# An order of its own for the three turns in which a four-stage pipeline fills

## The chip, the cores and the metric

One core of a Trainium2 chip runs the kernel. It has TensorE (PE; its weight loads are listed as PEld), VectorE (DVE), ScalarE (ACT), GpSimd (POOL) and SyncE (SP, here the issuer of DMAs), each of which takes its instructions in the order in which they were written; between engines only semaphores order the work. The metric is the device time of one execution in microseconds, and lower is better. TensorE has two clock levels, 2.4 and 1.2 GHz; the profile gives the granted level as a share, 1.00 or 0.50.

## What is computed

A decoder block over a batch of 16 sequences of 256 tokens, width 256. Cut to its three sublayers, each on a normalised input and with a residual:

```python
x = x + attn_block(layernorm(x))        # gated delta rule (16 heads of 16), then an MLP 256-1024-256 with gelu
x = x + cross_attention(layernorm(x), ctx_768)   # 16 heads, softmax over 256 context tokens
x = x + moe(layernorm(x))               # 8 experts; each takes its 512 best tokens of all 4096
```

The delta rule keeps a state S per head and walks over the tokens:

```python
S = S * g_t
S = S + b_t * outer(k_t, v_t - k_t @ S)
o_t = q_t @ S
```

## The kernel before

Phase 1 does the first two sublayers and the router for all sixteen batches; phase 2 picks each expert's tokens and runs the experts. Only phase 1 is touched.

Phase 1 cuts the work on one batch into four threads. Thread A normalises, makes q, k, v and the gates, and solves the 32x32 triangular systems of the delta rule in chunks of 32 tokens. Thread B carries the state through eight chunks, projects the result and runs the MLP. Thread X is the cross attention. Thread R finishes it and makes the router's shares. In a turn i, thread A works on batch i, B on batch i-1, X on i-2 and R on i-3. So there are 19 turns: turn 0 holds A alone, turn 1 A and B, turn 2 A, B and X, turns 3 to 15 all four, and turns 16 to 18 drain.

Within a turn every engine walks through one list, SCHEDULE, of (thread, stage, argument), and issues what it has to do for each entry, if the thread has a batch in this turn. The list thus sets how the threads interleave on each engine; inside a thread the order is given by the work. What follows uses these entries:

- A: "norm" and "h0" (two layer norms), "h1T" (transposes), "qkv" 0 and 1 (L1144, one per half of the tokens), "keys", "gates" 0 to 6, "khat", "decay", "kqT" 0 and 1 (transposes by PE, copied by ACT at L588), "scores" 0 to 3 (L1173; after 1 and 3 VectorE multiplies them, L896 and L897), "gC", "solve" 0 to 63 (L904 is the first instruction, L922 the last; in between ACT writes -A into T at L602, and VectorE does 60 small products and differences at L919 and L917), "apply" 0 to 3 (L1217, 64 matmuls each) and "turn" (transposes, whose copy by ACT at L617 ends the turn).
- B, c = 0 to 7: "u" c (L1241; with the read-out of the states at L1248 at c = 3 and 7), "s" c (L1275) and "state" c; then "own" and "out" (L1258), "oT" (transposes L1115, copy L640), "proj" (L1122; VectorE's sums at L951 and L952), "norm" 0 to 3 (L779 to L964), "h2T" (L970, transposes), and "mlp" 0 to 5: parts 0 to 3 are the first layer (L1310), 4 and 5 the second (L1317).
- X: "ctx", "kproj", "vproj", "h3T", "qproj" (projections), "split" of k and of q: ACT and VectorE split the 32-bit values in three parts (L1014 makes the last), SP sends them to DRAM (L457) and, when they are there, fetches them into the stacks k_stack and q_stack (L460). "s" 0 to 15 (L1366) needs both stacks whole, and VectorE takes the extreme of each head's scores (L1020); "nsplit" and "n" bring these into a form that TensorE can add; "t" 0 to 15, exponentials by ACT, "pv" 0 to 3, "oT" and "on".
- "warm" entries are pairs of matmuls without use (L1190) that TensorE does to keep its clock up. A "warm" of A is left out for the first batch.

`pipeline` runs the turns: `fixed(i)` unrolls one turn, and for engines other than TensorE a hardware loop runs turns 4 to 15; TensorE's turns are all unrolled.

Of the kernel before, what the change touches and what calls it, by code (L numbers as in the profile page):

```python
# [29 lines left out]
B, S, D = 16, 256, 256  # L30
# [77 lines left out]
def build(nc, ins, consts, out):  # L108
    table = nc.dram_tensor("token_table", (NT, ROW), F32).ap()
    with ExitStack() as outer:  # L110
        smax = outer.enter_context(nc.sbuf_tensor("smax", [P, NS, E, B], F32))
        con = outer.enter_context(nc.sbuf_tensor("con", [P, C_END], F32))
        chains = [outer.enter_context(nc.semaphore("chain_" + n))
                  for n in ("dve_A", "dve_B", "dve_X", "dve_R", "act", "pool")]
        with ExitStack() as ctx:
            phase1(nc, ctx, ins, consts, out, table, smax, con, chains)
        with ExitStack() as ctx:
            phase2(nc, ctx, ins, out, table, smax, con, chains)


def phase1(nc, ctx, ins, consts, out, table, smax, con, chains):
    def sb(name, shape, dt=F32):
        return ctx.enter_context(nc.sbuf_tensor(name, shape, dt))

    def sem(name):
        return ctx.enter_context(nc.semaphore(name))
# [20 lines left out]
    for name in ("attn_bo", "attn_ln1_g", "attn_ln1_b", "attn_ln2_g", "attn_ln2_b", "attn_b2",  # L147
# [15 lines left out]
    h0 = sb("h0", [P, NS, D])  # L163
    xsb = sb("xsb", [P, NS, D])
    h1 = sb("h1", [P, NS, D])
    h1T = sb("h1T", [P, KC, S])
# [14 lines left out]
    A = sb("A", [P, C, C])  # L181
# [18 lines left out]
    gC = sb("gC", [P, 2, NS, NJ])  # L200
# [11 lines left out]
    oT = sb("oT", [P, KC, S])  # L212
# [5 lines left out]
    oN, uB, h2T = U, U, oT  # L218
# [7 lines left out]
    h3T = sb("h3T", [P, KC, S])  # L226
# [41 lines left out]
    kn2, knorm, khat, gates, cX_ready, eX_ready, D_ready, Gm_ready, gam_ready = (  # L268
        sem(n) for n in ("kn2", "knorm", "khat", "gates", "cX_ready", "eX_ready", "D_ready",
                         "Gm_ready", "gam_ready"))  # L270
# [48 lines left out]
    at = 0  # L319
# [13 lines left out]
    for tile, name in ((xwk, "xattn_w_k"), (xwv, "xattn_w_v")):  # L333
# [47 lines left out]
    RING = ([("s", h) for h in range(H // 2 + 2)] + [("n", 0)] + [("s", h) for h in range(H // 2 + 2, H)]  # L381
            + [("t", 0), ("t", 1), ("n", 1)] + [("t", h) for h in range(2, H)])
    ring_banks = [psX[:, 0], psX[:, 1], psO[:, 0]]

    def ring_bank(kind, k):
        return ring_banks[RING.index((kind, k)) % len(ring_banks)]

    THREADS = "ABXR"
    DEPTH = len(THREADS)

    def pipeline(eng, stages, after=lambda: None, settle=lambda: None, looped=True):

        def turn(v_of, batch_of):
            for thread, stage, arg in SCHEDULE:
                n = THREADS.index(thread)
                if (thread, stage) in stages and n in v_of:
                    stages[thread, stage](v_of[n], batch_of[n], arg)
            after()

        def fixed(i):  # L400
            at = [n for n in range(DEPTH) if 0 <= i - n < B]
            turn({n: i - n + 1 for n in at}, {n: i - n for n in at})

        fixed(0)
        settle()
        for i in range(1, DEPTH):
            fixed(i)
        if looped:
            with eng.Fori(DEPTH, B) as i:
                turn({n: eng.snap(i - (n - 1)) for n in range(DEPTH)}, {n: i - n for n in range(DEPTH)})  # L410
        for i in range(B if looped else DEPTH, B + DEPTH - 1):
            fixed(i)

# [10 lines left out]
    def _(sp):  # L424
# [42 lines left out]
        def store_rows(v, b, _):  # L467
            sp.wait_ge(hx_ready, v)
            sp.dma_start(table_d[b], hx[:]).then_inc(hx_out, 16)

        pipeline(sp, {("A", "norm"): load_x, ("X", "ctx"): load_ctx, ("X", "split"): x_split, ("R", "proj"): store_x2,
                      ("R", "share"): store_rows})
        sp.wait_ge(x2_out, 16 * B)
# [5 lines left out]
    def _(pool):  # L479
# [26 lines left out]
        def hand(v, b, _):  # L506
# [8 lines left out]
            chain.clear()  # L515

        pipeline(pool, {("A", "kqT"): lambda v, b, n: sides(v, b, 0) if n else None, ("A", "hand"): hand})

    @block.scalar
    def _(act):  # L520
# [222 lines left out]
        def r_share(v, b, _):  # L743
            act.wait_ge(r_sub, v)
            fn(lg[:], lg[:], ACT.Exp).then_inc(r_exp, 1)

        pipeline(act, {
            ("A", "norm"): a_norm, ("A", "h0"): a_h0, ("A", "h1T"): a_h1T, ("A", "qkv"): a_qkv, ("A", "keys"): a_keys,
            ("A", "decay"): a_decay, ("A", "kqT"): a_kqT, ("A", "gC"): a_gC,
# [351 lines left out]
    def _(pe):  # L1101
# [243 lines left out]
        def ring_free(v, kind, k):  # L1345

            at = RING.index((kind, k)) - len(ring_banks)
            if at < 0:
# [4 lines left out]
                return  # L1353
            before, of = RING[at]
            if before == "s":
# [443 lines left out]
```

## Time and profile before

| | us |
|---|---|
| median of three runs | 1954.16 (1951.64 to 1961.92) |
| the profiled execution | 1950.57 |
| its span | 1948.7 |
| mean granted clock | 0.861 |
| busy: PE, DVE, ACT, POOL | 1582.6, 1291.3, 783.7, 203.8 |

The profiled execution's time lies 1.9 us above its span, which is what lies around the span; it is 3.6 us below the median. In the page's row of 40 slices (48.7 us each) TensorE is busy in tenths 4, 3, 6, 8, 8, 8, 9 in the first seven slices and 8 to 9 up to slice 33: the first turns are the thin ones of phase 1.

### The profile page before, as it was taken

How to read it: one execution, taken by the hardware profiler on the slowest of the kernel's cores; microseconds unless marked ns; L12 is line 12 of the kernel's file. 1: busy time of each engine (PE TensorE's matmuls, PEld its weight loads, DVE VectorE, ACT ScalarE, POOL GpSimd, SP SyncE). 2: the span in 40 equal slices, each digit the busy share in tenths (PEclk: the TensorE clock that was granted, in tenths of full speed). 3: DMA queues.
4: the chain of work that ended last, by engine and by line, in shares of the span. 5: the costliest groups of instructions: out<-in, count | busy, mean ns of one | idle time of the engine just before them, and what ended most of it. 6: DMA issues, size and time to landing. Idle time of an engine off the chain costs nothing. (4 is left out here: it accounts for less than half of the span.)

```text
span 1948.7 us, 49034 instructions
## 1 busy us (share of the span) xinstructions
PE 1582.6 (81%) x20412; PEld 1090.3 (56%) x20412; DVE 1291.3 (66%) x3349; ACT 783.7 (40%) x1706; POOL 203.8 (10%) x205
## 2 busy tenths in 40 slices
PE   4368889898898989888898989898989776219996
PEld 2246566656565656565666656565656453116664
DVE  3666968696969696969686878777877523582311
ACT  2125353545454544444444444444545252002221
POOL 2010101010101010000000000000000000014552
PEclk7569797989898989898988899898989797559998
DMA  4001211112121303030303030303030312702232
GB/s 135 8 5 35 37 47 36 47 36 52 31 58 25 66 17 66 17 67 16 70 13 78 5 81 2 81 2 81 2 76 2 76 32 40 212 9 48 45 52 24
DMA packets 74436, 89.17 MB, mean 46 GB/s; under 512 B 12784, under 2 KB 67600, under 8 KB 70032
## 3 DMA queue, kind: packets, MB, share of 16 engines
q1 hardware_dynamic: 67968, 76.97, 17.8%
q0 software_dynamic: 6144, 8.52, 2.8%
q8 instruction: 162, 2.65, 0.6%
q10 hardware_dynamic: 144, 0.88, 0.1%
q14 instruction: 18, 0.15, 0.0%
HBM read 61.04 MB, written 25.30 MB: 44 GB/s over the span
## 5 line engine op out<-in xcount | busy, mean ns | idle before, releaser
L919 DVE TENSOR_TENSOR tmp<-A,T 128x30 f32<-128x30 f32 (+14 forms) x480 | 162.7, 339 | 14.0
L917 DVE TENSOR_TENSOR T<-T,tmp 128x30 f32<-128x30 f32 (+14 forms) x480 | 162.6, 339 | 13.5
L1310 PE MATMUL psB<-oT,w 128*128 128x256 f32 x512 | 122.0, 388 | 19.0 <-ACT gel L659 18.3
L1020 DVE TENSOR_REDUCE nmax<-psX 128x2 f32<-128x512 f32 x176 | 116.4, 685 | 28.6 <-PE psX L1366 28.1
L1317 PE MATMUL psB<-w,gel 128*128 128x256 f32 x512 | 118.8, 385 | 4.4 <-ACT gel L659 4.4
L931 DVE TENSOR_TENSOR U<-U,psB 32x256 f32<-32x256 f32 x112 | 46.9, 418 | 104.3 <-PE psB L1241 102.9
L1310 PEld LDWEIGHTS psB<-oT,w 128*128 128x128 f32 x512 | 95.2, 193 | 37.2 <-ACT gel L659 24.3
L1317 PEld LDWEIGHTS psB<-w,gel 128*128 128x128 f32 x512 | 94.7, 190 | 24.2 <-ACT gel L659 12.0
L499 POOL TENSOR_TENSOR bg<-gt,gam 128x32 f32<-128x32 f32 x16 | 4.0, 253 | 993.4 <-DVE gam L882 993.4
L1698 DVE TENSOR_TENSOR y<-ps,bdn 128x256 f32<-128x256 f32 x32 | 13.4, 419 | 137.9 <-PE ps L1775 137.9
L1275 PE MATMUL psB<-U,Ke 32*128 32x128 f32 x448 | 89.6, 325 | 12.9 <-DVE U L931 11.6
L1144 PE MATMUL psA<-wqkv,h1T 128*128 128x512 f32 (+1 forms) x256 | 97.2, 524 | 1.8 <-ACT vbg L568 1.1
L1366 PE MATMUL psX<-k_stack,q_stack 128*128 128x256 bf16 x352 | 79.8, 333 | 14.9 <-DMA q_stack<-q_scratch 13.0
L1275 PEld LDWEIGHTS psB<-U,Ke 32*128 32x128 f32 x448 | 66.2, 209 | 45.3 <-DVE U L931 24.0
L710 ACT CAST nT<-psX 24x256 bf16<-24x256 f32 x32 | 11.6, 362 | 198.2 <-PE psX L1380 198.2
L1241 PE MATMUL psB<-St,WT 128*32 128x128 f32 x448 | 82.5, 314 | 6.7 <-DVE St L947 5.2
L979 DVE TENSOR_TENSOR x<-xu,psB 128x512 f32<-128x512 f32 x16 | 11.0, 687 | 102.1 <-PE psB L1317 102.1
L1598 ACT ACTIVATE mid<-ps,bup 128x512 f32<-128x512 f32 x40 | 27.5, 687 | 115.2 <-PE ps L1755 115.2
L1755 PE MATMUL ps<-tokT,wup 128*128 128x512 f32 x160 | 72.3, 608 | 1.2 <-ACT tokT L1591 1.2
L1771 PE MATMUL ps<-wdn,mid 128*128 128x256 f32 x320 | 71.2, 382 | 1.2 <-ACT mid L1602 1.1
L1190 PE MATMUL psA<-ident 128*128 128x512 bf16 x210 | 71.7, 470 | 0.3 <-ACT gC L595 0.3
L1173 PE MATMUL psA<-KQT 32*32 32x64 f32 x4096 | 67.1, 275 | 5.5 <-DVE GT L897 1.5
(302 smaller groups left out, 3885.1 us busy)
## 6 DMA issues: line engine op xcount, KB each, us to landing
q_stack<-q_scratch SPq DMA_DIRECT2D x128, 128.0 KB, 5.1
k_stack<-k_scratch SPq DMA_DIRECT2D x32, 384.0 KB, 5.2
k_scratch<-k_parts SPq DMA_DIRECT2D x96, 64.0 KB
q_scratch<-q_parts SPq DMA_DIRECT2D x96, 64.0 KB
wdn<-in_L_ffn_W_down SPq DMA_DIRECT2D x8, 640.0 KB
token_table<-hx SPq DMA_DIRECT2D x16, 264.0 KB, 2.2
xt<-in_x SPq DMA_DIRECT2D x16, 256.0 KB, 3.2
k_stack<-k_scratch SPq DMA_DIRECT2D x16, 256.0 KB, 6.2
```

The lines of the kernel that those rows point to most:

```text
L917: ca.note(TT(T[:, s + 1:C, 0:m], T[:, s + 1:C, 0:m], t3, ALU.subtract))
L919: ca.note(TT(t3, A[:, s + 1:C, s:s + 1].broadcast_to([P, n, m]), T[:, s:s + 1, 0:m].broadcast_to([P, n, m]), ALU.mult))
L1020: nc.vector.tensor_reduce(nmax[:, half, :, k], ring_bank("s", h).rearrange("p (t s) -> p t s", s=S), AX.X, ALU.min).then_inc(max_ready, 1)
L1144: last = mm(psA[:, bank, 0:hi - lo], h1T[:, c, n * P:(n + 1) * P], wqkv[:, c, lo:hi], start=(c == 0), stop=(c == KC - 1))
L1190: mm(bank.rearrange("p (k t) -> p k t", t=P), ident16[:], ident16[:].unsqueeze(1).broadcast_to([P, NQ, P]), start=True, stop=True)
L1241: last = mm(psB[own, 0, hg * P:(hg + 1) * P], WT[:, n, hg, own], St[:, c % RS, hg, :], start=True, stop=True)
L1275: last = mm(psB[:, 0, D + hg * P:D + (hg + 1) * P], Ke[own, n, hg * P:(hg + 1) * P], values[own, n, hg * P:(hg + 1) * P], start=True, stop ...
L1310: last = mm(psB[:, part % 2, m * S:(m + 1) * S], w1[:, c, fc * P:(fc + 1) * P], h2T[:, c, :], start=(c == 0), stop=(c == KC - 1))
L1317: last = mm(psB[:, 0, n * D:(n + 1) * D], gel[:, fc, n * P:(n + 1) * P], w2[:, fc, :], start=(fc == 0), stop=(fc == NF - 1))
L1366: last = mm(ring_bank("s", h)[:, t * S:(t + 1) * S], stack["q"][:, h, t * P:(t + 1) * P], stack["k"][:, h, :], start=True, stop=True)
L1755: last = mm(ps[:, 2 + k % 4, :], wup[:, e // GRP, c, k * P:(k + 1) * P], tokT[:, e % 2, c, :], start=(c == 0), stop=(c == KC - 1))
L1771: mm(ps[:, 6 + r // 2, r % 2 * D:(r % 2 + 1) * D], mid[:, k, r * P:(r + 1) * P], wdn[:, e, k, :], start=(k == 0 and r % 2 == 0), stop=False)
```

## The change

A second list, FILL, holds the same stages as SCHEDULE in another interleaving. Turns 0, 1 and 2 use it; turn 3, the loop and the draining turns keep SCHEDULE. Each thread's own order is the same in both lists. Of the "warm" entries, FILL has five of A for seven, and six of X for three.

```diff
+    FILL = [
+        ("A", "norm", 0), ("X", "norm", 0), ("B", "u", 0), ("X", "norm", 1), ("X", "ctx", 0), ("A", "norm", 1),
+        ("A", "norm", 2), ("B", "s", 0), ("A", "h0", 0), ("B", "state", 0), ("A", "h0", 1), ("X", "kproj", 0),
+        ("A", "h0", 2), ("A", "h0", 3), ("A", "warm", (0, 1)), ("B", "u", 1), ("A", "warm", (0, 2)),
+        ("A", "warm", (0, 3)), ("A", "h1T", 0), ("A", "streams", 0), ("A", "streams", 1), ("B", "s", 1),
+        ("X", "norm", 2), ("B", "state", 1), ("R", "onT", 0), ("X", "split", ("k", 0)),
+        ("X", "split", ("k", 1)), ("A", "qkv", 0), ("B", "u", 2), ("B", "s", 2), ("X", "vproj", 0),
+        ("B", "state", 2), ("A", "qkv", 1), ("B", "u", 3), ("X", "h3T", 0), ("A", "keys", 0), ("B", "s", 3),
+        ("X", "qproj", 0), ("A", "gates", 0), ("A", "khat", 0), ("B", "state", 3), ("A", "gates", 1),
+        ("A", "gates", 2), ("B", "u", 4), ("X", "split", ("q", 0)), ("X", "split", ("q", 1)), ("B", "s", 4),
+        ("B", "own", 0), ("B", "own", 1), ("B", "state", 4), ("A", "gates", 3), ("B", "u", 5),
+        ("A", "gates", 4), ("A", "gates", 5), ("A", "khat", 1), ("A", "khat", 2), ("X", "bias", 0),
+        ("A", "gates", 6), ("A", "decay", 0), ("A", "warm", (2, 2)), ("R", "proj", 0), ("A", "warm", (2, 4)),
+        ("B", "s", 5), ("B", "state", 5), ("A", "kqT", 0), ("A", "decay", 1), ("R", "norm", 0), ("B", "u", 6),
+        ("A", "kqT", 1), ("B", "s", 6), ("B", "state", 6), ("A", "scores", 0), ("B", "u", 7), ("B", "out", 0),
+        ("B", "out", 1), ("X", "s", 0), ("X", "warm", 1), ("X", "s", 1), ("X", "s", 2), ("X", "warm", 3),
...
+        ("A", "scores", 1), ("X", "nsplit", (0, 3)), ("B", "proj", 0), ("B", "norm", 0), ("X", "warm", 9),
+        ("B", "norm", 1), ("A", "scores", 2), ("X", "s", 9), ("X", "n", 0), ("X", "s", 10), ("X", "warm", 11),
+        ("X", "s", 11), ("X", "s", 12), ("X", "warm", 13), ("X", "s", 13), ("X", "s", 14), ("X", "s", 15),
+        ("B", "norm", 2), ("A", "scores", 3), ("X", "t", 0), ("X", "nsplit", (1, 0)), ("X", "nsplit", (1, 1)),
...
+        ("X", "t", 3), ("X", "t", 4), ("A", "gC", 0), ("A", "solve", 0), ("R", "norm", 1), ("A", "solve", 1),
+        ("X", "pv", 0), ("X", "t", 5), ("X", "t", 6), ("B", "norm", 3), ("X", "t", 7), ("B", "h2T", 0),
+        ("A", "solve", 2), ("A", "solve", 3), ("A", "solve", 4), ("B", "mlp", 0), ("A", "solve", 5),
...
+        ("A", "solve", 62), ("A", "solve", 63), ("B", "mlp", 5), ("X", "t", 12), ("X", "pv", 2), ("X", "t", 13),
+        ("X", "t", 14), ("R", "share", 0), ("X", "t", 15), ("X", "pv", 3), ("X", "oT", 1), ("A", "apply", 0),
+        ("X", "on", 0), ("A", "apply", 1), ("A", "apply", 2), ("A", "apply", 3), ("A", "turn", 0)]
...
-        def turn(v_of, batch_of):
-            for thread, stage, arg in SCHEDULE:
+        def turn(order, v_of, batch_of):
+            for thread, stage, arg in order:
...
-            turn({n: i - n + 1 for n in at}, {n: i - n for n in at})
+            order = FILL if i < DEPTH - 1 else SCHEDULE
+            turn(order, {n: i - n + 1 for n in at}, {n: i - n for n in at})
```

In SCHEDULE, "solve" 0 comes after "scores" 3 and "gC" too, but ahead of "out" 0, "oT", "proj" and all of B's "norm"; X's "h3T", "qproj" and the split of q come ahead of "qkv" 0 and 1 or between them; of X's "s", eleven come ahead of the solve; and "mlp" 5 comes between "apply" 1 and "apply" 2.

## Rows read from the trace of the kernel before

**Rows 1.** Windows: turns 1 and 2; length, busy times (instructions), clock, DMA share, GB/s

```profile
83.40:170.00 86.60, 65.52 (x1000) 46.95 (x1000) 56.03 (x140) 27.17 (x61) 6.40 (x8) 0.73 0.02 7
170.00:263.00 93.00, 82.29 (x1193) 55.77 (x1191) 69.68 (x169) 43.35 (x95) 6.40 (x8) 0.89 0.20 38
```

**Rows 2.** Timeline of ACT (start, duration, line, tiles): the copies that end turns 1, 2

```profile
170.09 0.59 ACT L617 COPY WT<-psA 128x512 f32<-128x512 f32 x1 [1.19 <-PE psA L1228]
...
263.12 0.59 ACT L617 COPY WT<-psA 128x512 f32<-128x512 f32 x1 [1.28 <-PE psA L1228]
```

**Rows 3.** Timeline of DVE: first and last instruction of the solve, turns 0 and 1

```profile
46.73 1.92 DVE L904 STREAM_TRANSPOSE A<-T 128x1024 f32<-128x1024 f32 x1
...
73.23 1.91 DVE L922 STREAM_TRANSPOSE Gm<-T 128x1024 f32<-128x1024 f32 x1
...
125.34 1.92 DVE L904 STREAM_TRANSPOSE A<-T 128x1024 f32<-128x1024 f32 x1
...
159.87 1.94 DVE L922 STREAM_TRANSPOSE Gm<-T 128x1024 f32<-128x1024 f32 x1
```

**Rows 4.** Timeline of DVE: its wait in the solve (turn 0), B's passes (turn 1)

```profile
51.16 0.09 DVE L911 MEMSET T<- 128x32 f32 x1 [1.25 <-ACT T L602]
...
141.67 0.87 DVE L961 SCALAR_TENSOR_TENSOR h<-U,mvB,row_attn_ln_g 128x256 f32<-128x256 f32 x2
...
142.47 0.68 DVE L964 TENSOR_TENSOR xu<-xu,row_attn_b 128x512 f32<-128x512 f32 x1
```

**Rows 5.** Windows: turn 1 from "gates" on, and on to B's projection

```profile
104.70:109.80 5.10, 1.67 (x21) 0.91 (x11) 4.82 (x14) 0.62 (x3) 0.00 (x0) 0.98 0.01 3
109.80:137.00 27.20, 23.91 (x457) 17.44 (x455) 15.83 (x33) 7.39 (x12) 4.11 (x5) 0.50 0.01 3
```

**Rows 6.** Timeline of turn 1: scores, own parts, warm pair, transposes, projection and its sum

```profile
115.56 2.49 PE L1173 MATMUL psA<-KQT 32*32 32x64 f32 x128
...
127.09 1.91 PE L1258 MATMUL psB<-U,Pm 32*32 32x16 f32 x128
...
129.35 1.03 PE L1190 MATMUL psA<-ident 128*128 128x512 bf16 x2 [0.35 <-ACT gC L595]
...
131.72 1.11 PE L1115 MATMUL psB<-con,U 128*128 128x128 f32 x4 [0.49 <-ACT U L636]
...
133.51 2.07 PE L1122 MATMUL psB<-wo,oT 128*128 128x256 f32 x4 [0.68 <-ACT oT L640]
...
137.21 0.69 DVE L951 TENSOR_TENSOR U<-h0B,psB 128x512 f32<-128x512 f32 x1 [1.88 <-PE psB L1122]
```

**Rows 7.** "apply" in turn 0 (timeline, then its window) and its second half in turn 1

```profile
75.28 2.57 PE L1217 MATMUL psA<-rhs,Gm 32*32 32x32 f32 x173 [26.74 <-DVE Gm L922]
79.39 1.38 PE L1217 MATMUL psA<-rhs,Gm 32*32 32x32 f32 x83 [1.53 <-issue]
...
75.20:83.50 8.30, 5.95 (x265) 5.38 (x265) 0.76 (x4) 1.29 (x4) 0.00 (x0) 0.50 0.02 4
...
166.87 1.35 PE L1217 MATMUL psA<-rhs,Gm 32*32 32x32 f32 x128
```

**Rows 8.** Timeline: last split of q and first scores of X, turns 2 and 17

```profile
190.94 0.68 DVE L1014 TENSOR_TENSOR q_parts<-q_rem,q_parts 128x512 bf16<-128x512 f32 x1
...
209.09 1.03 PE L1366 MATMUL psX<-k_stack,q_stack 128*128 128x256 bf16 x4
...
1607.41 0.69 DVE L1014 TENSOR_TENSOR q_parts<-q_rem,q_parts 128x512 bf16<-128x512 f32 x1 [0.68 <-ACT q_parts L689]
...
1623.29 1.04 PE L1366 MATMUL psX<-k_stack,q_stack 128*128 128x256 bf16 x4 [9.32 <-DMA q_stack<-q_scratch]
```

**Rows 9.** Timeline of PE: one "qkv" in turn 0 and in turn 2

```profile
15.34 5.68 PE L1144 MATMUL psA<-wqkv,h1T 128*128 128x512 f32 x8 [0.68 <-ACT h1T L561]
...
184.35 2.95 PE L1144 MATMUL psA<-wqkv,h1T 128*128 128x512 f32 x8
```

**Rows 10.** Timeline of DVE, turn 2: two of the sixteen reductions of X

```profile
209.97 1.29 DVE L1020 TENSOR_REDUCE nmax<-psX 128x2 f32<-128x512 f32 x2
```

More of the change, by code:

```diff
@@ L409, in pipeline @@
             with eng.Fori(DEPTH, B) as i:
-                turn({n: eng.snap(i - (n - 1)) for n in range(DEPTH)}, {n: i - n for n in range(DEPTH)})
+                turn(SCHEDULE, {n: eng.snap(i - (n - 1)) for n in range(DEPTH)}, {n: i - n for n in range(DEPTH)})
         for i in range(B if looped else DEPTH, B + DEPTH - 1):
```

17 rows, old and new, of the table FILL are left out of this document.

## The prediction, made before the changed kernel was run

> **What bounds the kernel now.** I read the row of 40 slices first: phase 1 is thin at its beginning and even after it. Then I found the ends of the turns by the copy that closes each [rows 2] and laid a window over each turn that the change reaches [rows 1]. Turn 0 holds thread A alone, and A's own order is the same in both lists, so turn 0 keeps its time. Turns 1 and 2, 86.6 and 93.0 us, are all that can change. That is 180 us of 1950.57, and a change of 0.5% (9.8 us, about what a measurement of this kernel can tell from no change) would have to be 5% of them.
>
> In neither turn does an engine work throughout: in turn 1 VectorE is busy 56.0 of 86.6 and TensorE 65.5; in turn 2 they are busy 69.7 and 82.3 of 93.0 [rows 1]. So the end of a turn is set by a chain across engines, and this chain runs through A: gates, transposes, scores, then the solve on VectorE, then "apply" and "turn". In turn 0, with nothing in between, the solve takes 28.4 us (46.73 to 75.14); in turn 1 it takes 36.5 (125.34 to 161.81) [rows 3]. The 8.1 us between the two are B's work on VectorE and VectorE's wait for B's projection, 1.88 of it in one piece [rows 6]. That is the reserve in turn 1. Behind the solve the tail lasts 8.3 us, from 161.81 to 170.09 [rows 2, 3].
>
> **Turn 1, part by part.** FILL takes "out", "oT", "proj" and "norm" 0 to 2 out of the solve and puts them in front of it, between the scores. It brings B's states forward so that this can be. I take the begin of the scores as unchanged, at 115.56 [rows 6]: one step of B ("u" and "s" 2) less stands ahead of "qkv" 0, one round trip of B more ("state" 4, "u" 5) among the gates, and I allow 1.5 us either way.
>
> From there the new chain, with the low clock level that this stretch has now (granted 0.50 from 109.8 to 137.0 [rows 5]), goes: half the first scores 1.25; the last "u" with its read-out, which I take like the own parts, 1.9; the own parts 1.9; ACT's copy 0.6; transposes 1.1; the other half of the scores 1.25; the projection from 133.51 to 137.21, 3.7; VectorE's two sums 1.3 (passes like the 0.69 there, started 0.6 apart); statistics 1.0 (an estimate, one and a half such passes); two products with the scores 1.3 [all rows 6; ACT's copy is an estimate by the passes of 0.59 in rows 2]. Together 15.3, so the solve starts at 130.9, 5.5 later than now.
>
> At the high level TensorE's terms, 11.1, shrink by the ratio of "qkv" in turn 0 and turn 2, 5.68 to 2.95 [rows 9], to 5.8, and the solve starts at 125.6. Which level? Now TensorE works 1.67 of the 5.1 us before the clock falls [rows 5]. FILL moves "u" 5, "s" 5 and two warm pairs into this hole, which may hold the clock or not; no row tells.
>
> In the solve there remain B's "norm" 3 (0.87 and 0.68) and "h2T" (0.87 again), less the 1.25 us in which VectorE waits for ACT anyway [rows 4]: 1.2 us over turn 0's 28.4. The solve then ends 29.6 after its start: at 160.5 (low) or 155.2 (high), now 161.8.
>
> The tail. Now "mlp" 5 stands between the halves of "apply". FILL puts it ahead, and one would subtract it: first half 1.35, then the second half, copies and transposes from 166.87 to 170.09, makes 4.6 for 8.3 [rows 2, 7]. But turn 0 has just this tail without an MLP in it, and it too takes 8.3 (from 75.14 to the end of its window, 83.4): TensorE comes out of idleness, the granted clock is 0.50, and after 173 of 256 small matmuls it stands 1.53 us with nothing to wait for [rows 1, 3, 7]. In the new turn 1 the MLP ends early, so TensorE again idles before "apply". I take turn 0's 8.3, and 4.6 as the other bound. The Trainium skill's page "TensorE: Matmul & The Clock Gate", Part 1, says that the low level is the default and that activity lifts it; by that rule the earlier MLP gives its gain back through the clock. Turn 0's granted 0.50 agrees, and a rule-free reading would have given 4.6.
>
> Turn 1 ends at 168.8 (low), 163.5 (high), or 159.8 (high, short tail), for 170.1: -1.3, -6.6 or -10.3. I take -4, midway between the first two.
>
> **Turn 2, part by part.** Here X comes in, and FILL is not kind to it. Its query projection stood ahead of both "qkv"; now both come first, 2 x 2.95 [rows 9]. The split of q ended at 191.62, 21.5 after the turn's begin; I put it at 27.4. Its parts go through DRAM. Turn 17 shows the whole trip bare: split done at 1608.10, first scores at 1623.29 after a wait of 9.32 for the stack, so 15.2 [rows 8]. X's scores can begin at 42.6, for 39.0 now (209.09). SP's queue holds only these transfers here and the next loads behind them, which nobody awaits yet. If TensorE is late instead, because B's last "s", "u" and the own parts now stand ahead (about 5, by the low-level terms of turn 1), it is 44.
>
> Then VectorE is the bound up to the solve, since all of X's reductions now stand ahead of it (eleven do now): 0.4 to the first; 16 reductions started 0.6 apart, 9.6 [rows 10]; two pairs of products with the scores 2.6; B's sums 1.3 and statistics 1.0; eight small steps of "nsplit" at an estimated 0.2, 1.6. Sum 16.5. The solve starts at 59.1 to 60.5 and ends, 29.6 later, at 88.7 to 90.1. The tail has "on" in it (8 transposes, twice the 4 of rows 6 at the high level, about 1.1): 4.6 + 1.1 = 5.7, or turn 0's 8.3. The turn lasts 94.4 to 98.4, now 93.0: +1.4 to +5.4. TensorE works almost to the end of this solve, so the clock should be high and only the gap of 1.53 may come; I take +3.
>
> **Edits that I cost at little.** If turn 1's tail runs low, so does turn 2's begin, and "kproj", ahead of A's second norm on ACT's queue, takes up to 1.9 more (by the ratio of rows 9): +1. The warm pairs are two fewer in turn 1 and one more in turn 2; they stand where TensorE waits for ACT or VectorE, and uncovered a pair is worth 1.0 at the low level [rows 6]. GpSimd's "hand" waits for B's sum and moves ahead of the solve with it; it is free there. Turn 3 begins from the same state but for X's and B's last sums, which come earlier; I give it 0, with 1 either way.
>
> **The sum.** -4 + 3 + 1 + 0 = 0. On the profiled execution that is 1950.6; the median of the runs shown is 3.6 above it, and I forecast the median: 1954.
>
> **Rivals.**
> 1. The reserve comes whole: clock high in turn 1, short tail, turn 2 at its lower bound, turn 3 a little earlier: -10.3 + 1.4 - 1 = -10, so 1944. For it: the hole of rows 5 is filled. Against it: turn 0's tail. Chance 0.10.
> 2. Slower. The clock stays low through turn 2's head (over the whole turn it is 0.89 now [rows 1]). The key, value and query projections and both "qkv" then all stand ahead of the split of q on TensorE's queue: 3 x 1.9 + 2 x 2.7 = 11.1 (by rows 9). With -1.3 and +3 from above this makes +13, so 1967. It decides only if the low level lasts beyond the second "qkv"; lifted at the first, it costs 1.9, which is in my sum. The page on the clock gate, by its Part 1, would lift it there, as the work is dense. Chance 0.08.
> 3. In turn 2 TensorE, not VectorE, ends last in the solve's stretch: X's last "t" and "pv" now stand behind "mlp" 5. Late by some 3 us, total +3, so 1957. Chance 0.12.
>
> My forecast has 0.70. That FILL isn't reached can be excluded: it is chosen by the turn's number when the kernel is built.
>
> **Range and chances.** The bounds of the parts give -7 to +8; the median of three runs itself has moved between 1951.6 and 1961.9. I take 1946 to 1962. Faster by over 0.5%: 0.10 (rival 1). Slower: 0.08 (rival 2). Within: 0.82.
>
> **What would show it.** Right: turn 1 shorter by 1 to 7, turn 2 longer by 1 to 5, the solve of turn 1 near 29.6, that of turn 2 starting near 59 after its begin; VectorE or TensorE waiting for q_stack or for X's first scores at about 42; a tail of about 8 in turn 1 at granted 0.50. Wrong: a high clock from 110 to 130; a tail below 6; a solve in turn 2 starting before 55; a change in the turns from 4 on.

## The result and the profile after

| | before | after |
|---|---|---|
| median, run side by side | 1952.03 (1944.04 to 1961.92, 20 runs) | 1963.97 (1958.02 to 1971.53, 20 runs) |
| the profiled execution, its span | 1950.57, 1948.7 | 1968.83, 1967.0 |
| turn 1 | 86.6 | 86.1 |
| turn 2 | 93.0 | 104.5 |
| turn 3 | 97.9 | 100.1 |
| turns 4 to 15 together | 1145.6 | 1149.0 |
| all that follows | 442.1 | 444.5 |

After over before is 1.006, with a 95% interval of 1.0046 to 1.0074: slower by 0.6%. I had forecast 1954 in a range of 1946 to 1962, and within 0.5%. The turns in the table run from one closing copy to the next [rows 2]. Of the 18.3 us between the two spans, turn 2 holds 11.4.

The windows over turns 1 and 2 of the changed kernel (columns as in [rows 1], which they answer):

```profile
82.80:168.90 86.10, 67.34 (x996) 49.42 (x997) 55.02 (x140) 27.36 (x61) 6.32 (x8) 0.68 0.03 7
168.90:273.40 104.50, 87.10 (x1196) 59.08 (x1195) 70.89 (x172) 43.83 (x96) 6.31 (x8) 0.86 0.18 34
```

VectorE does what it did in turn 2 (70.9 for 69.7 us), in 11.5 us more. The next four lines cut turn 2 at the split of q and at the solve: first the kernel before, up to its solve's start at 220.06, then the changed one, up to 234.26.

```profile
170.10:190.70 20.60, 18.03 (x94) 11.62 (x93) 10.45 (x29) 12.41 (x32) 0.00 (x0) 1.00 0.32 71
190.70:220.10 29.40, 24.79 (x490) 16.52 (x489) 25.02 (x54) 7.62 (x21) 4.11 (x5) 0.71 0.40 67
```

```profile
168.90:190.70 21.80, 18.91 (x94) 12.16 (x93) 11.17 (x29) 12.47 (x37) 0.00 (x0) 0.97 0.28 64
190.70:234.30 43.60, 34.13 (x645) 22.09 (x644) 29.26 (x66) 9.96 (x21) 6.31 (x8) 0.73 0.28 47
```

Ahead of the solve VectorE is idle for 50.0 - 10.45 - 25.02 = 14.5 us before, and for 65.4 - 11.17 - 29.26 = 25.0 us after: 10.5 us more, nearly the whole loss. The longest idle pieces stand in the waits of VectorE in the second of these windows (who waits at which line, for whom; total, times, longest):

```profile
DVE nmax L1064 <- PE psX L1410: 6.5, 4, 5.2
DVE U L975 <- PE psB L1285: 4.0, 3, 1.7
DVE dSm L983 <- PE psB L1319: 1.5, 1, 1.5
```

The kernel before has hardly any wait for X's scores in its second window:

```profile
DVE nmax L1020 <- PE psX L1366: 0.3, 1, 0.3
```

VectorE waits for X's first scores. Why these come late, the timeline of TensorE shows. First come A's transposes, of the kernel before (29.2 us after its turn's begin) and of the changed one (33.3), then what stands ahead of X's scores in the changed one:

```profile
199.32 1.97 PE L1155 MATMUL psA<-con,kqP 128*128 128x128 f32 x8 [2.29 <-DVE kqP L870]
```

```profile
202.15 1.10 PE L1199 MATMUL psA<-con,kqP 128*128 128x128 f32 x8 [0.91 <-DVE kqP L914]
...
212.04 1.36 PE L1302 MATMUL psB<-U,Pm 32*32 32x16 f32 x84
215.48 0.83 PE L1302 MATMUL psB<-U,Pm 32*32 32x16 f32 x44 [2.08 <-issue]
216.24 0.61 PE L1410 MATMUL psX<-k_stack,q_stack 128*128 128x256 bf16 x2
```

X's first scores, at 216.24, wait for no transfer. They stand behind B's own parts, and in the middle of these TensorE stops for 2.08 us though nothing that the profile shows holds it. Most of this runs at the low clock. The windows from 204 on (A's scores begin at 209.1):

```profile
204.00:213.00 9.00, 8.05 (x172) 6.24 (x176) 4.74 (x10) 3.42 (x5) 4.03 (x5) 0.50 1.02 145
213.00:217.00 4.00, 1.92 (x75) 1.44 (x68) 0.12 (x1) 0.58 (x1) 0.00 (x0) 0.50 0.05 11
217.00:221.00 4.00, 4.00 (x15) 2.06 (x14) 3.00 (x5) 0.00 (x0) 0.00 (x0) 0.50 0.00 0
```

The kernel before has 0.50 in this part of its turn 2 too, from 197 to 210.

The lines that answer to [rows 2, 3]: the copies that end turns 1 and 2, then the first and last instructions of the two solves.

```profile
168.90 0.59 ACT L661 COPY WT<-psA 128x512 f32<-128x512 f32 x1 [2.06 <-PE psA L1272]
...
273.37 0.58 ACT L661 COPY WT<-psA 128x512 f32<-128x512 f32 x1 [2.72 <-PE psA L1272]
```

```profile
130.91 1.93 DVE L948 STREAM_TRANSPOSE A<-T 128x1024 f32<-128x1024 f32 x1
...
158.46 1.90 DVE L966 STREAM_TRANSPOSE Gm<-T 128x1024 f32<-128x1024 f32 x1
...
234.26 1.92 DVE L948 STREAM_TRANSPOSE A<-T 128x1024 f32<-128x1024 f32 x1
...
262.96 1.98 DVE L966 STREAM_TRANSPOSE Gm<-T 128x1024 f32<-128x1024 f32 x1
```

In what follows, "at 47.3" in turn 2 means 47.3 us after that turn's begin (168.90 here). So X's first scores come at 47.3, the solve starts at 65.4 and ends at 96.0, and the tail takes 8.4. Before, these were 39.0, 50.0, 84.5 and 8.5: the solve starts 15.4 us later and is 3.9 shorter.

### The profile page after: what moved, and what is told of

Same layout as the page of the kernel before. It is cut to its first block and busy times, and to the rows that moved or that the text cites. A ratio compares the mean times of both kernels' runs of the same rounds, so it can differ in the third digit from the quotient of the medians.

```text
span 1967.0 us, 49031 instructions
## 1 busy us (share of the span) xinstructions
PE 1593.5 (81%) x20410; PEld 1098.7 (56%) x20410; DVE 1290.3 (66%) x3349; ACT 784.2 (40%) x1706; POOL 203.5 (10%) x205
## 3 DMA queue, kind: packets, MB, share of 16 engines
q8 instruction: 162, 2.65, 0.5%
## 5 line engine op out<-in xcount | busy, mean ns | idle before, releaser
L975 DVE TENSOR_TENSOR U<-U,psB 32x256 f32<-32x256 f32 x112 | 46.9, 418 | 106.3 <-PE psB L1285 104.8
L1410 PE MATMUL psX<-k_stack,q_stack 128*128 128x256 bf16 x352 | 78.4, 329 | 14.1 <-DMA q_stack<-q_scratch 12.3
L1261 PE MATMUL psA<-rhs,Gm 32*32 32x32 f32 x4096 | 46.1, 199 | 36.5 <-DVE Gm L966 30.9
L1285 PEld LDWEIGHTS psB<-St,WT 128*32 128x32 f32 x448 | 45.6, 123 | 47.2 <-issue 29.7
```

The lines of the kernel that those rows point to most:

```text
L975: TT(U[own, n, :], U0[own, n, :], psB[own, 0, 0:D], ALU.subtract).then_inc(U_ready if c < STEPS - 1 else U_last, 1)
L1285: last = mm(psB[own, 0, hg * P:(hg + 1) * P], WT[:, n, hg, own], St[:, c % RS, hg, :], start=True, stop=True)
L1410: last = mm(ring_bank("s", h)[:, t * S:(t + 1) * S], stack["q"][:, h, t * P:(t + 1) * P], stack["k"][:, h, :], start=True, stop=True)
```

## Experiments: which turn

FILL in one turn alone:

```diff
-            order = FILL if i < DEPTH - 1 else SCHEDULE
+            order = FILL if i == 1 else SCHEDULE
```

> FILL in turn 1 alone; turns 0 and 2 keep SCHEDULE. The changed kernel's turns were 86.1 (turn 1; 86.6 before) and 104.5 (turn 2; 93.0 before). Theory (the loss is turn 2's order): turn 1 lasts 86.1, turn 2 93 to 94, turn 3 97.9, the whole is within 3 us of the kernel before. Rival (turn 1's new order hands turn 2 something late: states, clock, buffers): turn 2 stays over 100 and the whole is 8 or more slower.

Measured: turns 1 to 3 at 84.9, 94.9 and 94.0; 1950.23 for 1951.6, ratio 0.999 (0.9969 to 1.0011). The same for turn 2:

```diff
-            order = FILL if i < DEPTH - 1 else SCHEDULE
+            order = FILL if i == 2 else SCHEDULE
```

> FILL in turn 2 alone. Theory (the loss is turn 2's order): turn 1 86.6, turn 2 104 to 105 with its solve starting 65 us after the turn's begin, turn 3 99 to 100, whole 11 to 14 us slower than the kernel before. Rival (turn 1 brings it): turn 2 below 97 and the whole within 4 us. The turns from 4 on were 0.3 us each longer in the changed kernel; if that is no effect of the order they are 95.5 here.

Measured: turns 1 to 3 at 86.6, 106.1 and 97.7; ratio 1.0058 (1.0035 to 1.0081). So turn 2's order alone makes the loss, and turn 1's new order neither gains nor costs what can be told. Turn 3 is not touched: 97.7 here, 94.0 in the run above, 97.9 before. It moves by some 4 us between kernels that leave it alone. So do the others: in the traces that keep its order turn 1 lasts 84.6 to 89.7, and turn 2 lasts 93.0 to 95.7. A difference of 3 us in one turn of one trace tells little.

## Experiments: what in turn 2

X's query path back in its old place, and with it, in the lines left out, the split of k and "vproj" (FILL in turn 2 alone, here and in what follows, unless said; `moved` puts entries ahead of another one):

```diff
+    FILL = moved(FILL, [("X", "norm", 2)], ("A", "h0", 3))
...
+    FILL = moved(FILL, [("X", "h3T", 0)], ("A", "h1T", 0))
+    FILL = moved(FILL, [("X", "qproj", 0)], ("A", "streams", 1))
+    FILL = moved(FILL, [("X", "split", ("q", 0)), ("X", "split", ("q", 1))], ("A", "qkv", 1))
```

> FILL in turn 2 alone, with X's third norm, its transposes, query projection and both splits back in their places ahead of qkv 1. In the changed kernel, counted from turn 2's begin: split of q done at 28.0, first transposes of A's keys at 33.3, X's first scores at 47.3, solve start at 65.4, turn 104.5. Theory Q (the query path behind both qkv is half of the loss, for it holds up the split and with it A's gates): split at 21.5, transposes at 29.2, X's first scores at 43, solve start at 61, turn 100. Theory O (what stands ahead of X's scores on TensorE: B's last read-out and own parts): transposes earlier, but X's first scores not before 46 and the turn over 102.

Measured: the split is done at 23.1, but the transposes of A's keys begin at 35.2, later than before the move, X's first scores at 46.9, the solve at 65.1; the turn lasts 105.1. Theory Q alone is out. Why the transposes come later was not tested; "qkv" 1 now comes later for A, and B's chunks still stand among A's gates.

B's last read-out and own parts put behind X's first scores:

```diff
+    FILL = moved(FILL, [("B", "u", 7)], ("X", "s", 4))
+    FILL = moved(FILL, [("B", "out", 0)], ("X", "s", 7))
+    FILL = moved(FILL, [("B", "out", 1)], ("X", "s", 8))
+    FILL = moved(FILL, [("B", "oT", 0)], ("A", "scores", 1))
```

> FILL in turn 2 alone, with B's last read-out (u 7) put behind four of X's scores, the own parts behind seven and eight, and B's transposes behind that; X's query path stays late. Theory O: X's first scores start when the stack has landed, 43.2 after the turn's begin, for 47.3; VectorE waits 4 us less ahead of the solve, solve start 61, turn 100. Theory Q alone (the late split): X's first scores stay at 47 or the solve start stays at 65, turn 104. Third possibility: X's scores come earlier but B's chain (own parts, transposes, projection, sums) now ends last ahead of the solve; then solve start 63 to 66 with VectorE waiting for B's projection.

Measured: turn 103.1. X's first scores now wait for the stack and start at 43.3, as expected, but the solve starts at 64.7. TensorE's and VectorE's timelines:

```profile
213.50 0.61 PE L1419 MATMUL psX<-k_stack,q_stack 128*128 128x256 bf16 x2 [2.03 <-DMA q_stack<-q_scratch]
```

```profile
234.89 1.95 DVE L957 STREAM_TRANSPOSE A<-T 128x1024 f32<-128x1024 f32 x1
```

Four us gained at the first scores are lost behind them: TensorE, at 0.50 up to 219, is busy with these scores and with what was moved among them, almost without a break, and VectorE waits for it seven more times (4.2 us together). So the place of the own parts alone does not hold the solve back either. That left the clock. Thirteen warm pairs in the holes between 17 and 40 (`with_pairs` puts so many ahead of an entry; those marked 7 wait for nothing and write a bank that X's query projection has left):

```diff
+    FILL = with_pairs(FILL, {("X", "h3T", 0): (2, 2), ("B", "u", 4): (7, 1), ("B", "s", 4): (7, 1), ("B", "u", 5): (7, 3),
+                             ("A", "kqT", 0): (7, 2), ("B", "u", 6): (7, 2), ("A", "kqT", 1): (7, 1),
+                             ("A", "scores", 0): (7, 1)})
...
-            full_array(psA[:, 1])
+            full_array(psX[:, 1] if phase == 7 else psA[:, 1])
```

> FILL in turn 2 alone, with thirteen more warm pairs put where TensorE stood idle between 17 and 40 us after the turn's begin, to hold the clock that fell there (0.50 from 204 to 221 in the changed kernel). Theory C (the loss beyond my forecast is the low clock): granted clock near 1.00 from 24 to 57, X's first scores when the stack lands, 43.2, no waits of VectorE for X's scores after the first, solve start 60 as I had forecast, turn 98 to 100. Rival (the round trips of B set the pace whatever the clock): clock high, but X's first scores not before 46 and the solve start at 63 or later; or the pairs stand in the way and nothing is gained.

Measured: X's first scores at 46.3, solve at 64.0, turn 104.0. The windows show that the clock was held, and then lost again; the rows of TensorE show to what:

```profile
190.00:204.00 14.00, 12.39 (x189) 6.91 (x189) 11.24 (x25) 6.04 (x13) 1.23 (x2) 1.00 0.37 71
204.00:208.00 4.00, 3.39 (x94) 2.29 (x92) 2.14 (x5) 1.01 (x1) 2.90 (x4) 1.00 1.08 131
208.00:213.00 5.00, 0.67 (x55) 0.56 (x55) 0.07 (x1) 0.00 (x0) 0.00 (x0) 0.84 0.49 95
213.00:217.00 4.00, 3.92 (x84) 2.58 (x84) 1.55 (x3) 0.59 (x1) 0.00 (x0) 0.50 0.02 4
```

```profile
208.22 0.63 PE L1312 MATMUL psB<-U,Pm 32*32 32x16 f32 x54 [0.17 <-DVE U L985]
213.08 1.21 PE L1312 MATMUL psB<-U,Pm 32*32 32x16 f32 x74 [4.23 <-issue]
214.22 0.61 PE L1420 MATMUL psX<-k_stack,q_stack 128*128 128x256 bf16 x2
```

A faster TensorE reaches the own parts earlier and stops in them for 4.23 us, twice as long as in the changed kernel. During this time the DMA engines are full of the stack's load (share 1.08, then 0.49). The page's table of queues names one that carries instructions (queue and kind, packets, MB, share; here the changed kernel's):

```profile
q8 instruction: 162, 2.65, 0.5%
```

That is 16.4 KB a packet. One such packet starts at 210.6 and has landed at 211.8; TensorE goes on at 213.08. In the changed kernel one lands at 214.2, and TensorE goes on at 215.48.

The traces show that this is no chance. Count TensorE's instructions in order of time (weight loads, matmuls and its own waits). Phase 1 of the seventeen traces has 124 gaps of over 0.3 us with "issue" as their only reason. Every one stands at a count that leaves 193 or 194 when divided by 256, and 1.20 to 1.61 us behind the landing of the last packet. So these gaps are waits for the next packet of instructions, at the point where one packet ends and the next begins; such a point is called a cut here. In each trace the median packet starts 0.82 to 0.93 us after TensorE has passed a cut. The one in front of the 4.23 us started 4.4 us after it, the one in front of the 2.08 us 3.5, both with the stack's load on the DMA engines.

Both together, the own parts late as above and the pairs with five more:

```diff
-                             ("A", "scores", 0): (7, 1)})
+                             ("A", "scores", 0): (7, 1), ("X", "s", 0): (7, 5)})
```

> FILL in turn 2 alone, with the warm pairs of the run before that held the clock (and five more ahead of X's first scores), and with B's last read-out and own parts put behind X's first scores. In the run with the pairs alone TensorE stood 4.23 us inside B's own parts with nothing to wait for, the instruction queue's 16 KB packet landing late among the loads of the stack, and the clock fell after it. Theory I (low clock plus this gap are all that my forecast of turn 2 lacked): no such gap, X's first scores when the stack lands, 42 to 43.5 after the turn's begin, at the high clock, VectorE fed without waits over 0.5 us, solve start 59 to 61 as I had worked out, turn 97 to 100. Rival (B's projection, now later, or TensorE's work between X's scores is the bound anyway): solve start 63 or later, turn 102 or more.

```profile
212.85 0.39 PE L1429 MATMUL psX<-k_stack,q_stack 128*128 128x256 bf16 x2 [0.95 <-DMA q_stack<-q_scratch]
```

```profile
231.75 1.94 DVE L967 STREAM_TRANSPOSE A<-T 128x1024 f32<-128x1024 f32 x1
```

```profile
194.50:213.00 18.50, 15.34 (x264) 8.57 (x263) 11.79 (x24) 5.81 (x11) 4.12 (x5) 1.00 0.60 98
213.00:231.70 18.70, 15.81 (x404) 9.99 (x402) 16.05 (x36) 2.91 (x7) 2.28 (x3) 1.00 0.03 9
```

The turn begins at 170.49. The first scores wait for the stack and come at 42.4, the clock is 1.00, no gap, and the solve starts at 61.3 and takes 29.6; the turn lasts 99.3. Theory I holds in the main: with both cures the solve starts 65.4 - 61.3 = 4.1 us earlier, and each cure alone gave 1.4 or less. The 4.1 is not the worth of clock and gap alone, as the own parts' own time has gone from in front of X's scores as well. VectorE still waited 1.23 us for A's second scores, more than the 0.5 expected. And the turn is still 3.6 to 6.3 us longer than with the order of before (93.0 to 95.7): that much stays with the order, where I had taken +3. With X's query path moved as above as well, the pairs then being:

```diff
+    FILL = with_pairs(FILL, {("B", "u", 3): (7, 1), ("B", "u", 4): (7, 2), ("B", "s", 4): (7, 1), ("B", "u", 5): (7, 3),
+                             ("A", "kqT", 0): (7, 2), ("B", "u", 6): (7, 2), ("A", "kqT", 1): (7, 1),
+                             ("A", "scores", 0): (7, 1)})
```

> The same with X's query path back ahead of qkv 1. Theory Q under a high clock (then the stack's landing sets X's first scores, and the split of q, 6 us earlier, moves it): split of q at 21.5, stack at 37 to 38, X's first scores at 40 to 41 behind the first scores of A, solve start 56 to 58, turn 94 to 97: FILL's turn 2 then costs 1 to 4 us over the order of before (93.0), the whole of the loss being the split, the clock and the gap. Rival: A's transposes come later for it, as they did when the query path alone was moved (35.2 for 33.3), and nothing is gained over the run beside it.

Measured: transposes at 35.6, first scores at 43.1 without a wait for the stack, solve at 62.3, turn 101.5. The rival holds: the stack is early, but A's scores are late.

Two mixed orders took each thread's entries against A's from either list. B's placed as before, X's as in FILL:

```diff
+    MIXED = mixed(SCHEDULE, FILL)
...
+            order = MIXED if i == 2 else SCHEDULE
```

> Turn 2 alone has a mixed order: A's entries, X's placed against them as in FILL, B's placed against them as in SCHEDULE (its last read-out, own parts, projection and norms behind the solve's first instruction again). The turn with the whole FILL had 104 to 106 us, solve start at 65.4 (counted from the turn's begin), first transposes of the keys at 33.3, X's first scores at 47.3. Theory B (the loss is B's chain of chunks, brought forward: each chunk is a round trip between TensorE and VectorE, and the trips stand in A's way on both queues): transposes at 29 to 30, X's first scores when the stack lands, 43 to 44, solve start 58 to 60, turn 96 to 98. Theory X (the loss is X: the late query path and all sixteen scores ahead of the solve): solve start 63 to 65, turn 102 or more.

And the other way round:

```diff
+    MIXED = mixed(FILL, SCHEDULE)
```

> The other half: turn 2 alone, B's entries placed against A's as in FILL, X's as in SCHEDULE (query path early, eleven scores ahead of the solve). Theory B: the split of q ends at 22 but the transposes are no earlier than 32, X's first scores at 46 or later, solve start 59 to 61 (five reductions, 3.0 us, fewer ahead of it), turn 98 to 101. Theory X: solve start 53 to 56, turn 93 to 96.

Measured: 118.8 and 114.6 us, worse than either list. With B as before, transposes at 31.3 and X's first scores at 43.1 behind 3.75 us of waiting for the stack, so B's chunks do hold A up, by some 2 us; but the solve started at 65.1, behind 2.42 us of waiting for B's last "u", which this order puts in front of it. With X as before, transposes at 40.6, first scores at 53.0, solve at 66.9. Such an order makes stalls of its own, and they settle little beyond the transposes.

## Experiments: clock elsewhere

In turn 1 alone, FILL with twelve pairs:

```diff
+    at = FILL.index(("A", "apply", 0))
+    FILL = FILL[:at] + [("A", "warm", (5, k)) for k in range(8)] + FILL[at:]
+    at = FILL.index(("B", "u", 4))
+    FILL = FILL[:at] + [("A", "warm", (2, k)) for k in range(5, 9)] + FILL[at:]
```

> FILL in turn 1 alone, with four warm pairs ahead of B's fifth chunk (TensorE idle 98.6 to 100.6, after which the clock fell) and eight ahead of the first part of apply (TensorE idle 4.2 us). Theory: with the high clock turn 1 gets what I had worked out for it: solve start 125.6 instead of 131, tail 4.6 to 6 instead of 8.5, turn 1 at 78 to 81 instead of 85 to 86, all else as before. Rival: the clock falls elsewhere (solve start 129 to 131), only the tail gains, turn 1 at 83 to 84; or the gap without a reason inside apply stays, tail 7.5 or more.

Measured: solve start 129.7, turn 1 at 84.3; the clock held to 108 and was 0.50 from 109 to 124; the tail was 8.3, with a gap of 2.24 in "apply". The rival holds: four pairs move the fall, they do not prevent it. And the order of before with eight pairs in turn 2:

```diff
+    NEXT = with_pairs(SCHEDULE, {("B", "u", 4): (7, 1), ("B", "s", 4): (7, 1), ("A", "kqT", 0): (7, 2), ("B", "u", 5): (7, 1),
+                                 ("A", "kqT", 1): (7, 1), ("B", "s", 5): (7, 1), ("A", "scores", 0): (7, 1)})
```

> The order of before in all turns, with eight warm pairs in turn 2 between the fifth chunk of B and A's scores, where the granted clock was 0.50 from 30 to 41 after the turn's begin. Theory C: that low stretch costs the kernel before as well; held high, X's first scores come at 37 (the stack's landing) for 39.0, solve start 47 to 48.5 for 50.0, turn 90 to 92 for 93.0. Rival: VectorE and the stack set the pace and the turn stays within 1 us of 93.0, or the pairs delay what stands behind them and it grows.

Measured: granted 1.00 throughout the turn, solve start 48.6, turn 92.6. The solve comes 1.4 us sooner and the tail, at 9.4 for 8.5, takes most of it back.

## Experiments: the whole

The changed kernel with turn 2 so mended (MEND is FILL with the own parts late and all eighteen pairs):

```diff
-            order = FILL if i < DEPTH - 1 else SCHEDULE
+            order = MEND if i == 2 else FILL if i < DEPTH - 1 else SCHEDULE
```

> The whole change, with the order of turn 2 mended as in the run before (warm pairs, B's last read-out and own parts behind X's first scores); turns 0 and 1 use FILL as it is. Theory (turn 2's first scores and the low clock and the gap around them are what the change lost beyond my forecast; the rest of its loss is the order itself): turn 1 at 84 to 86, turn 2 at 98 to 100, solve start 60 to 62 after the turn's begin; the changed kernel's ratio of 1.006 falls to 1.002 to 1.004, which is the +3 of turn 2 that I forecast, at its upper bound, without the gain that I forecast for turn 1. Rival (the turns regained are given back behind them: turn 3, the loop): turn 2 at 98 to 100 but a ratio of 1.005 or more.

Measured: turn 1 at 85.7, turn 2 at 100.0 (solve start 61.5), and yet 1964.01 for 1952.34, ratio 1.007 (1.0052 to 1.0088). The rival held for the total. In the trace, what turn 2 regained went in turns 4 to 15, 1154.1 us for 1145.6; this trace is of the shortest of six executions, 1962.20. In it, turns 4 to 15 go as follows. Nearly all of them last 94.8 to 96.0 us, as before; two last 99.3 and 99.8. The changed kernel has one such turn, of 99.5, and its rows show what it is. First TensorE, with the second half of the MLP in the turn before and then the long turn; then windows: the tail of the turn before it, and of the long turn from the gap's half of "apply" on.

```profile
1225.37 3.72 PE L1361 MATMUL psB<-w,gel 128*128 128x256 f32 x16
...
1319.65 1.30 PE L1261 MATMUL psA<-rhs,Gm 32*32 32x32 f32 x123
1322.98 0.25 PE L1261 MATMUL psA<-rhs,Gm 32*32 32x32 f32 x5 [2.03 <-issue]
1323.16 5.41 PE L1361 MATMUL psB<-w,gel 128*128 128x256 f32 x16
```

```profile
1224.00:1232.30 8.30, 8.27 (x289) 7.17 (x288) 1.52 (x3) 1.29 (x4) 0.00 (x0) 1.00 0.01 4
1319.50:1323.00 3.50, 1.47 (x128) 1.23 (x126) 0.00 (x0) 0.00 (x0) 0.00 (x0) 1.00 0.02 5
1323.00:1331.80 8.80, 8.75 (x165) 7.22 (x164) 1.54 (x3) 1.31 (x5) 0.00 (x0) 0.81 0.02 4
```

TensorE stops for 2.03 us five passes ahead of the end of its 128, the granted clock falls, and the MLP behind it takes 5.41 us where the turn before took 3.72. 2.03 + 1.69 = 3.7 of the 4.0 that such a turn is longer. In the mended kernel one of the two gaps stands right behind those passes:

```profile
1121.01 1.39 PE L1281 MATMUL psA<-rhs,Gm 32*32 32x32 f32 x128
1124.44 1.89 PE L1381 MATMUL psB<-w,gel 128*128 128x256 f32 x5 [2.05 <-issue]
```

TensorE's turns are unrolled, so its instructions are read one after another through the 162 packets. Any instruction added early moves the cuts in all later turns. Three kernels with small matmuls in the idle part of turn 0 were to test that:

```diff
+            if phase == 8:
+                pe.wait_ge(gC_sb, v)
+                mm(psA[:, 1, 0:NJ], gamE[:, 0, 0:P], lastsel, start=True, stop=True)
+                return
...
+    at = SCHEDULE.index(("A", "apply", 0))
+    FIRST = SCHEDULE[:at] + [("A", "warm", (8, k)) for k in range(17)] + SCHEDULE[at:]
...
+            order = FIRST if i == 0 else SCHEDULE
```

This is the kernel before with 17; the mended one has 47 in FILL's turn 0, the changed one 1.

> The mended change, with 47 small matmuls (each two passes) in turn 0, where TensorE waits for VectorE's solve: with them TensorE has 256 instructions (128 matmul passes, 128 weight loads) more than the kernel before, 16 KB at 64 bytes each by the size and number of the instruction packets. Theory S (where the stream is cut decides the single long turns): behind turn 2 the cuts fall as in the kernel before, turns 4 to 15 take 1146 us with no turn of 99, ratio 1.002 to 1.004. Rival H (what turn 2 hands on): turns 4 to 15 stay at 1152 or more and the ratio at 1.006 or more.

> The order of before in all turns, with 17 such matmuls in turn 0: TensorE has 20,446 matmul passes, as many as the mended change, for 20,412. Theory S: turns 0 to 3 as before, but one or two turns of 99 among 4 to 15, 1149 to 1154 us for 1145.6, and a ratio of 1.002 to 1.005. Rival H: nothing changes, turns 4 to 15 at 1146, ratio within 1.001 of 1.

> The changed kernel as it is, with one such matmul in turn 0: TensorE has 20,412 matmul passes, as many as the kernel before, for 20,410. Theory S: the turn of 99.5 among turns 4 to 15 goes, they take 1146 for 1149.0, turn 2 stays at 104 to 105, ratio 1.004 to 1.005 for 1.006. Rival H: the turn of 99.5 stays.

Measured: the order of before, shifted: ratio 1.0028 (1.0004 to 1.0052), turns 4 to 15 at 1150.7 with one of 99.3. The mended change, shifted: 1.0049 (1.0028 to 1.007), 1149.8, one turn of 99.4 for two. The changed kernel with one matmul more: 1.0067 (1.0045 to 1.0088), 1149.8, a turn of 99.5, another one than in the changed kernel. So 17 small matmuls without any use, in a time when TensorE is idle, made the kernel before 0.3% slower, with an interval that just excludes no change. That the long turn did it is not shown. Each kernel has one trace, while the executions of the kernel before and of its shifted form lie 17 and 24 us apart, and the run with FILL in turn 1 alone has such a turn too, of 99.6 with a gap of 2.24, at a ratio of 0.999.

Theory S holds for where a gap can stand, at the cuts, but not for whether one comes. The two kernels that were to bring back the cuts of before did so: from turn 4 on they are one instruction off (in the mended one the 256 instructions more made 163 packets of 162). Each has a long turn all the same. The mixed order with X as before has the very cuts of the kernel before from turn 4 on, and turns of 99.8 and 99.6 with gaps of 2.41 and 2.29, where the kernel before has no gap over 0.8 us and no turn over 95.8. What decides it stays open. And the mended kernels' totals, 1.007 and 1.0049, can't be told apart. How much of the changed kernel's 0.6% is its cuts, and how much turn 2, stays open: its turn 2 explains 11.4 of 11.9 us, but when 4.5 of these were cured the total did not show it.

## Why the prediction was wrong

- **Turn 0 keeps its time.** 82.8 for 83.5. Right.
- **Turn 1, -4.** The low case came out to a few tenths: solve start 130.9 forecast, 130.91 measured; end 160.5 and 160.36; tail 8.3 and 8.54, with a gap of 1.73 where turn 0 had 1.53; turn end 168.8 and 168.90. But the value that I took stood midway between this and the high case, and the high case did not come. The right term was -0.5 in length, 3.5 less gain; the clock stood at 0.50 from 102 to 141.
- **Turn 2, +3.** Here the prediction failed, by 8.4. The split of q: 27.4 forecast, 28.0 measured. The stack: 42.6 forecast; in two runs in which TensorE waited for it, 43.3 and 42.4. Right so far. The first step that failed is "if TensorE is late instead, ... it is 44": it was 47.3. The 44 is 39.0 and some 5 us for "u", "s" and the own parts. It leaves A's transposes where they were, and so puts at nothing, without a reason, that they start at 33.3 for 29.2. (More chunks of B stand among the gates, each a round trip on both queues; with B's chunks as before they started at 31.3.) From the transposes to X's first scores it then took 14.1 for 9.8, so 4.3 more, near the 5 allowed, but 2.08 of it was the gap, at a clock that was low from 204 to 221. The second step that failed is "VectorE is the bound up to the solve", 16.5: it took 18.0, as VectorE waited 1.5 us more for scores from a TensorE that was at the low clock up to 221. With clock and gap cured X's first scores came at 42.4, but the stretch took 18.9 at a clock of 1.00, with the own parts now in it; so the 16.5 was too short there too, and the solve started at 61.3, just outside my 59.1 to 60.5. Solve 29.6 forecast, 30.7 measured (29.6 when cured); tail 5.7 to 8.3 forecast, 8.4 measured. The turn so cured lasts 99.3, just past my upper bound of 98.4.
- **"kproj" at the low clock, +1.** Nothing: granted 0.97 up to 190.7.
- **Turn 3, 0 with 1 either way.** +2.2 in the changed kernel, -0.1 with FILL in turn 2 alone, -3.9 with FILL in turn 1 alone. Not shown to be the change's.
- **The turns from 4 on, nothing.** I named a change there as a sign of error, and there was one: 3.4 us, one long turn. It is not shown to be the change's.
- **The range.** Its -7 to +8 is wider than its parts as I took them: the low turn 1 with the upper bound of turn 2, +1 and +1 make +6.1. The median came out 11.9 us slower.
- **Rivals.** The time came out near the second, 1967, by another road: the clock was high through turn 2's head (0.97 up to 190.7) and fell behind it, to 0.52 from 197 to 200 and to 0.50 from 204 on. The third put TensorE's lateness into the solve; it lay ahead of it.

On the clock, the page "TensorE: Matmul & The Clock Gate" of the Trainium skill, Part 1, says that the low level is the default and that activity lifts it. The trace agrees: the clock fell to 0.50 behind the 4.23 us gap and was 1.00 where pairs filled the holes. I used the rule for the tail of turn 1 and for the second rival, but not for the thin stretch in front of X's scores in turn 2. That stretch stood at 0.71 before, and I let VectorE be the bound in it at any clock.

## What to carry to other kernels

Where work is brought forward, ask what feeds the stage that now stands first: here X's scores, and all that stood ahead of them on TensorE, at the clock that the stretch will have. When two things hold one stage up, curing either shows little (64.0 and 64.7 for 65.4) and curing both does (61.3). And a gain in one stretch of a long unrolled program is confirmed by the total, not by the stretch alone: instructions added or taken early move the cuts, and with them the places where TensorE can stall, in turns that nobody edited.

## What the runs showed of the hardware

A long row of small matmuls can stop TensorE for about 2 us with nothing to wait for that the timeline shows: 1.53 in turn 0 [rows 7], 1.73 and 2.08 in turns 1 and 2 of the changed kernel, 2.03 in the loop, 4.23 when a large DMA load was running. The Trainium skill's page "Advanced Engine Details and Errata", section ISA Cache, says that a cache line holds 16 KB, 256 instructions. The trace agrees: 2.65 MB in 162 packets, and TensorE's 20,410 passes with as many weight loads would fill 159 lines of 256. That the gaps are waits for such a packet follows from their places: all 124 stand at the same count within 256 instructions, 1.20 to 1.61 us behind a packet's landing. Why a packet starts early enough at one cut and not at the next stays open, but for the two in turn 2 that started late under the stack's load. A gap can cost twice, the time itself and the clock that falls behind it: 2.03 us, and 5.41 for 3.72 in the MLP part that followed.
